# A mixture of experts in 80 passes of two half tiles instead of 96 passes of one tile

**Trace summary.** How to read it: one execution, slowest core, us unless ns; L and a number is a source line. 1 busy time by engine, 2 the same in 40 slices (tenths; PEclk the granted TensorE clock), 3 DMA queues, 4 the chain that set the end, 5 groups by cost and what they waited for, 6 DMA issues and landing times. The chain is left out here.

```text
span 2853.4 us, 30761 instructions
## 1 busy us (share of the span) xinstructions
PE 2519.3 (88%) x9729; PEld 1129.8 (40%) x9730; DVE 1193.1 (42%) x1787; ACT 680.5 (24%) x1307; POOL 836.1 (29%) x876
## 2 busy tenths in 40 slices
PE   4469989989989768998998999797999899999987
PEld 1133343343444324334333433333444455555532
DVE  3846647648530336435523633521400122222237
ACT  1021131130121233263153344232000011111122
POOL 3716317327210323232221322110160122222245
PEclk7579989989989979798989989578999999999998
DMA  7401132041150100001000100005240356565346
GB/s 236 151 0 49 30 111 74 26 133 56 48 162 0 55 16 19 16 1 48 15 1 14 36 1 1 30 1 200 88 188 0 109 183 218 187 205 196 130 126 195
DMA packets 133301, 239.34 MB, mean 84 GB/s; under 512 B 12016, under 2 KB 64368, under 8 KB 133200
## 3 DMA queue, kind: packets, MB, share of 16 engines
q1 hardware_dynamic: 107600, 154.09, 16.7%
q0 software_dynamic: 25600, 83.91, 8.7%
HBM read 223.94 MB, written 88.21 MB: 109 GB/s over the span
## 5 line engine op out<-in xcount | busy, mean ns | idle before, releaser
L383 POOL TENSOR_TENSOR large<-xpT,dbc 128x512 f32<-128x512 f32 x224 | 291.9, 1333 | 86.7 <-DMA dbc<-delta_rows 62.8
L426 DVE TENSOR_TENSOR_SCAN large<-ps,large 128x512 f32<-128x512 f32 x256 | 290.9, 1196 | 36.1 <-POOL large L383 36.1
L2066 PE MATMUL ps_expert<-w_gu,rowsT 128*128 x768 | 267.6, 492 | 8.8 <-DMA w_dn<-in_w_dn 8.4
L911 PE MATMUL ps<-large,x_inT 128*128 128x512 f32 x384 | 196.6, 640 | 11.0 <-SPq L1575 10.1
L1146 DVE TENSOR_TENSOR sq<-sq 128x2048 f32<-128x2048 f32 (+1 forms) x64 | 95.5, 1492 | 226.7 <-POOL sq L1101 226.7
L2086 PE MATMUL ps_expert<-w_dn,hT_exp 96*128 x384 | 180.8, 592 | 0.6 <-DVE hT_exp L2125 0.6
L2066 PEld LDWEIGHTS ps_expert<-w_gu,rowsT 128*128 128x128 f32 x768 | 139.3, 191 | 88.3 <-issue 12.0
L266 PE MATMUL ps<-large,ones_at 128*32 128x512 f32 x512 | 82.1, 718 | 86.0 <-DVE large L426 86.0
L1476 DVE TENSOR_REDUCE most<-ps 128x2 f32<-128x256 f32 (+3 forms) x128 | 103.5, 823 | 126.4 <-PE ps L1258 126.1
L2162 POOL DMA_DIRECT2D expert_out<-y_exp x96 | 52.5, 547 | 354.0 <-ACT y_exp L2140 347.6
L1439 POOL TENSOR_SCALAR_AFFINE_SELECT eT<-eT 128x256 f32<-128x256 f32 x128 | 71.7, 560 | 253.2 <-ACT eT L1394 253.2
(11 more groups left out here) (279 smaller groups left out, 3853.5 us busy)
## 6 DMA issues: line engine op xcount, KB each, us to landing
w_gu<-in_w_gu SPq DMA_DIRECT2D x96, 768.0 KB
w_dn<-in_w_dn SPq DMA_DIRECT2D x96, 384.0 KB
expert_rows<-zeros SPq DMA_DIRECT2D x4, 6144.0 KB, 27.0
rows<-expert_rows POOLq DMA_DIRECT2D x96, 256.0 KB, 3.1
expert_out<-y_exp POOLq DMA_DIRECT2D x96, 256.0 KB, 2.5
dbc<-delta_rows SPq DMA_DIRECT2D x64, 256.0 KB, 3.2
x<-x SPq DMA_DIRECT2D x12, 1024.0 KB, 4.5
x_inT<-in_xT SPq DMA_DIRECT2D x4, 1024.0 KB, 7.1
```

Source lines behind the costliest of these rows:

```text
L383: nc.gpsimd.tensor_tensor(A.u[:, i % RING, :], A.xpT[:, c, :], A.dbc[:, s % DRING, :], ALU.mult).then_inc(sem["product"], 1)
L426: nc.vector.tensor_tensor_scan(A.h[:, i % HRING, :], decay_ps[:, c, s:s + 1].to_broadcast([P, S]), A.u[:, i % RING, :], 0.0, ALU.mult, ALU ...
L911: last = nc.tensor.matmul(st.ps[:, n, :], st.xT_in[:, k, j * P:(j + 1) * P], st.w_qkv[:, k, n * E:(n + 1) * E], start=(k == 0), stop=(k == ...
L2066: last = nc.tensor.matmul(ps[:, 2 + p, 0:2 * INNER], rowsT[:, p, k, :], w_gu[:, bass.ds(at, 1), k, :].rearrange("p a n -> p (a n)"), start ...
```

**Timings so far.**

| what | before |
|---|---|
| median of three runs | 2859.17 us (2858.31 to 2859.22) |
| the profiled execution | 2855.16 us, span 2853.4 us |
| gate/up matmuls, line 2066 | 768, busy 267.6 us |
| down matmuls, line 2086 | 384, busy 180.8 us, 592 ns each |
| TensorE busy from 2500 to 2600 us | 100.00 us of 100.00, granted clock 1.00 |
| ScalarE and VectorE busy there | 18.88 and 27.46 us |
| TensorE's waits for late weights, line 2066 | 8.4 us, 4 times |
| SyncE's queue waiting for the load before, line 2037 | 85.9 us, 32 times, longest 3.8 |

**Reference program.**

```python
shared = silu(x @ ws_gate) * (x @ ws_up) @ ws_down
probs = softmax(x @ router_w)
topw, topi = top_k(probs, 4)
topw = topw / sum(topw)
combine = zeros((T, 32)).at[arange(T)[:, None], topi].add(topw)
g = einsum('th,ehi->eti', x, w_gate)      # h 512, i 192
u = einsum('th,ehi->eti', x, w_up)
hmid = silu(g) * u
routed = einsum('eti,te,eih->th', hmid, combine, w_down)
x = layernorm(x + shared + routed)
```

**Modification.** Experts are padded to half tiles of 64 rows, at most 160 halves, and a pass takes two halves, which may be of different experts: 80 passes. The first half's matmuls use columns 0 to 63 of TensorE and the ring's weights. The second half's use columns 64 to 127 and a copy of its weights: ScalarE copies gate and up (1536 columns) for the next pass behind this pass's silu, VectorE copies down (1024 columns) behind the copy of the transposed hidden rows. The ring has eight slots. SyncE issues four conditional loads in each pass, on four semaphores by half and parity. Expert, slot and whether it is new come packed in one number per pass, which four engines read and take apart. x_last now shares memory with acc.

```diff
-TILES = TOK * TOP // P + EXPERTS
+PART = P // 2
+TILES = (TOK * TOP // PART + EXPERTS) // 2
 SLOTS = TILES * P
-WRING = 4
+WRING = 8
+RING_AT, FRESH_AT, NEXT_AT = 5, 8, 9
...
-                nc.vector.tensor_scalar(need_i[:, 1, :], need_i[:, 0, :], 7, None, ALU.arith_shift_right
+                nc.vector.tensor_scalar(need_i[:, 1, :], need_i[:, 0, :], 6, None, ALU.arith_shift_right
...
+                nc.vector.scalar_tensor_tensor(table[:, 0:1], table_f[:, 0, 1:2], float(1 << NEXT_AT),
+                                               table_f[:, 0, 0:1], ALU.mult, ALU.add).then_inc(sem["table_part"], 1)
...
+        own_gu = sb("own_gu", [P, 2, KC, 2 * INNER])
+        own_dn = sb("own_dn", [P, 2, E])
...
-                    expert = sp.value_load(M.tile_info[0:1, bass.ds(q, 1)], min_val=0, max_val=EXPERTS - 1)
-                    at = sp.value_load(M.ring_at[1:2, bass.ds(q, 1)], min_val=0, max_val=WRING - 1)
-                    fresh = sp.value_load(M.tile_info[2:3, bass.ds(q, 1)], min_val=0, max_val=1)
-                    if later(i, WRING // 2):
-                        sp.wait_ge(sem["y_psum"], q - WRING + 1)
-                    if later(i, 1) or p:
-                        sp.wait_ge(sem["w_loaded"], 32 * (q - 1) + 32)
-                    new = fresh > 0
-                    sp.dma_start(w_gu[:, bass.ds(at, 1), :, :].rearrange("p a k n -> p (a k n)"),
-                                 T["w_gu"][bass.ds(expert, 1), :, :].rearrange("a p n -> p (a n)"), cond=new
-                                 ).then_inc(sem["w_loaded"], 16)
-                    sp.dma_start(w_dn[0:HALF_IN, bass.ds(at, 1), :, :].rearrange("p a k n -> p (a k n)"),
-                                 T["w_dn"][bass.ds(expert, 1), :, :].rearrange("a p n -> p (a n)"), cond=new
-                                 ).then_inc(sem["w_loaded"], 16)
+                    both = sp.value_load(M.tile_info[0:1, bass.ds(q, 1)], min_val=0, max_val=top)
+                    if later(i, WRING // 4):
+                        sp.wait_ge(sem["y_psum"], q - WRING // 2 + 1)
+                    for part in range(2):
+                        one = both // (1 << NEXT_AT) if part else both % (1 << NEXT_AT)
+                        expert, at, new = one % EXPERTS, one // EXPERTS % WRING, one // (EXPERTS * WRING) > 0
+                        if later(i, 1):
+                            sp.wait_ge(w_loaded[part][p], 32 * (i - 1) + 32)
+                        sp.dma_start(w_gu[:, bass.ds(at, 1), :, :].rearrange("p a k n -> p (a k n)"),
+                                     T["w_gu"][bass.ds(expert, 1), :, :].rearrange("a p n -> p (a n)"), cond=new
+                                     ).then_inc(w_loaded[part][p], 16)
...
+                        sp.dma_start(w_dn[0:HALF_IN, bass.ds(at, 1), :, :].rearrange("p a k n -> p (a k n)"),
+                                     T["w_dn"][bass.ds(expert, 1), :, :].rearrange("a p n -> p (a n)"), cond=new
+                                     ).then_inc(w_loaded[part][p], 16)
...
-                    return pe.value_load(M.ring_at[1:2, bass.ds(number(i, p), 1)], min_val=0, max_val=WRING - 1)
+                    both = pe.value_load(M.tile_info[0:1, bass.ds(number(i, p), 1)], min_val=0, max_val=top)
+                    return (both >> RING_AT) & (WRING - 1)
...
-                    pe.wait_ge(sem["w_loaded"], 32 * (number(i, p) + 1))
+                    pe.wait_ge(w_loaded[0][p], 32 * (i + 1))
+                    pe.wait_ge(sem["gu_copied"], number(i, p) + 1)
                     pe.wait_ge(sem["rowT_ready"], number(i, p) + 1)
                     if later(i, 1):
                         pe.wait_ge(sem["h_rows"], number(i, p) - 1)
                     for k in range(KC):
-                        last = nc.tensor.matmul(ps[:, 2 + p, 0:2 * INNER], rowsT[:, p, k, :],
-                                                w_gu[:, bass.ds(at, 1), k, :].rearrange("p a n -> p (a n)"),
-                                                start=(k == 0), stop=(k == KC - 1))
+                        nc.tensor.matmul(ps[0:PART, 2 + p, 0:2 * INNER], rowsT[:, p, k, 0:PART],
+                                         w_gu[:, bass.ds(at, 1), k, :].rearrange("p a n -> p (a n)"),
+                                         start=(k == 0), stop=(k == KC - 1), tile_position=(0, 0))
+                        last = nc.tensor.matmul(ps[PART:P, 2 + p, 0:2 * INNER], rowsT[:, p, k, PART:P],
+                                                own_gu[:, p, k, :], start=(k == 0), stop=(k == KC - 1),
+                                                tile_position=(0, PART))
                     last.then_inc(sem["gu_psum"], 1)
...
+                    pe.wait_ge(sem["dn_copied"], number(i, p) + 1)
                     if later(i, 1):
                         pe.wait_ge(sem["y_ready"], number(i, p) - 1)
                     for c in range(2):
-                        last = nc.tensor.matmul(ps[:, 6 + p, :], hT[:, p, c, :],
-                                                w_dn[0:HALF_IN, bass.ds(at, 1), c, :].rearrange("p a n -> p (a n)"),
-                                                start=(c == 0), stop=(c == 1))
+                        nc.tensor.matmul(ps[0:PART, 6 + p, :], hT[:, p, c, 0:PART],
+                                         w_dn[0:HALF_IN, bass.ds(at, 1), c, :].rearrange("p a n -> p (a n)"),
+                                         start=(c == 0), stop=(c == 1), tile_position=(0, 0))
+                        last = nc.tensor.matmul(ps[PART:P, 6 + p, :], hT[:, p, c, PART:P], own_dn[0:HALF_IN, c, :],
+                                                start=(c == 0), stop=(c == 1), tile_position=(0, PART))
                     last.then_inc(sem["y_psum"], 1)
...
+                def copy_dn(i, p):
+                    both = dve.value_load(M.tile_info[0:1, bass.ds(number(i, p), 1)], min_val=0, max_val=top)
+                    at = (both >> (NEXT_AT + RING_AT)) & (WRING - 1)
+                    if later(i, 1) or p:
+                        dve.wait_ge(sem["y_psum"], number(i, p))
+                    dve.wait_ge(w_loaded[0][p], 32 * (i + 1))
+                    dve.wait_ge(w_loaded[1][p], 32 * (i + 1))
+                    nc.vector.tensor_copy(own_dn[0:HALF_IN, :, :].rearrange("p c n -> p (c n)"),
+                                          w_dn[0:HALF_IN, bass.ds(at, 1), :, :].rearrange("p a c n -> p (a c n)")
+                                          ).then_inc(sem["dn_copied"], 1)
...
+                    copy_dn(i, p)
...
+                def copy_gu(i, p):
+                    both = act.value_load(M.tile_info[0:1, bass.ds(number(i, p), 1)], min_val=0, max_val=top)
+                    at = (both >> (NEXT_AT + RING_AT)) & (WRING - 1)
+                    if later(i, 1):
+                        act.wait_ge(sem["gu_psum"], number(i, p) - 1)
+                    act.wait_ge(w_loaded[0][p], 32 * (i + 1))
+                    act.wait_ge(w_loaded[1][p], 32 * (i + 1))
+                    nc.scalar.activation(own_gu[:, p, :, :].rearrange("p k n -> p (k n)"),
+                                         w_gu[:, bass.ds(at, 1), :, :].rearrange("p a k n -> p (a k n)"), ACT.Copy
+                                         ).then_inc(sem["gu_copied"], 1)
...
+                    if after(i, p, 1):
+                        copy_gu(*after(i, p, 1))
                     if after(i, p, -1):
                         out_rows(*after(i, p, -1))
+                copy_gu(0, 0)
...
-        M.x_last = held("x_last", [P, NT, E])
+        M.x_last = M.acc[:, TT - NT:TT, :]
```

More of the change, by code:

```diff
@@ L1698, in dispatch_pass @@
         iota = sb("iota", [P, EXPERTS])
-        tile_no = sb("tile_no", [P, 3])
+        tile_no = sb("tile_no", [P, 4])
         ident = sb("ident_d", [P, P])
@@ L1723, in dispatch_pass @@
         base = sb("base", [P, EXPERTS])
-        passed = sb("passed", [P, 4, EXPERTS])
-        sums = sb("passed_sums", [P, 4])
+        passed = sb("passed", [P, 6, EXPERTS])
+        sums = sb("passed_sums", [P, 6])
+        table_i = sb("table_i", [P, 4, 2], I32)
+        table_f = sb("table_f", [P, 3, 2])
         table = sb("table", [P, 4])
@@ L1790, in _ @@
                 down(0, 1)
-                pe.wait_ge(sem["table_part"], 3)
-                pe.wait_ge(sem["passed_sum"], 4)
+                pe.wait_ge(sem["table_part"], 2)
                 nc.tensor.transpose(ps[0:4, 3, 0:P], table[:, :], ident[:, :]).then_inc(sem["table_psum"], 1)
@@ L1894, in _ @@
                 dve.wait_ge(sem["step_ready"], 9)
-                nc.vector.tensor_scalar(need_f[:, :], count[:, 0, TT - 1, :], float(P - 1), None, ALU.add
+                nc.vector.tensor_scalar(need_f[:, :], count[:, 0, TT - 1, :], float(PART - 1), None, ALU.add
                                         ).then_inc(sem["tiles_real"], 1)
@@ L1912, in _ @@
                 dve.wait_ge(sem["starts_ready"], 1)
-                nc.vector.tensor_scalar(base[:, :], starts[:, :], float(P), None, ALU.mult).then_inc(sem["base_ready"], 1)
```

(39 more changed lines are left out.)

**Forecast.** The prediction took TensorE to bound the mixture stage, so passes times its time for one: 2859 - 80 (fewer passes) + 24 (column changes) + 6 (copy, late loads, first copy) = 2809, rounded to 2810 us, range 2786 to 2840.

**Effect.** Run time stayed within half a per cent, down by 0.47%.

The kernel takes 2844.84 us (median of 5 runs, 2841.82 to 2848.94), a ratio of 0.9953 to the kernel before (95% interval 0.9939 to 0.9968): 14 us faster, where 49 were forecast. 2844.84 lies outside the stated range of 2786 to 2840 us.

What follows compares the result with a forecast made beforehand.

Steps and rivals of the forecast that it cites:

- Fewer passes: Mixture stage: 16 of 96 passes removed at 4.98 us of TensorE's time each, 80 us off.
- Two half tiles in the time of one: Mixture-stage matmuls: column tiles run side by side, so two halves cost about what one whole tile does.
- The change between whole and half columns: TensorE in each mixture pass: one pair of changes, an estimated 0.3 us, +24 us in all.
- The copy on ScalarE: ScalarE's 1536-column copy, estimated 1.5 us, begins after the silu and must end before the next gate/up.
- It just fits, with perhaps 0.1 us lost in some passes: Silu and copy on ScalarE from 2503.49 reach about 2505.4 with gaps; gate/up started at 2505.59.
- the term of 6 us for the copy, late loads and the first pass: Mixture stage: copy's small losses, a few more late loads and the first copy ahead of the first pass, +6 us together.
- The forecast's strongest way to the other side: Copy, register reads and late second loads don't fit; pass grows past 5.98 us, say 6.2, giving 2877 us; slower 0.10.
- Late weights: Mixture-stage weights needed about 2 us earlier, so a few more late loads, within the +6 us; before, 8.4 us in all.

**Why the prediction was wrong.**

**The main cause.** Of the gain of 16 fewer passes, 47 us were lost to a register read on ScalarE in the wrong place. Behind each silu ScalarE read the next pass's packed number from memory into a register, checked its bounds, took it apart and only then began its copy of 1536 columns: the copy began 0.83 us after the silu's end on average (57.8 us in 70 passes), up to 1.3. TensorE needs the copy for the next gate/up and waited for it in 74 of 80 passes, so a pass took 5.86 us instead of the 5.26 that its own work needs. The waits add up to 47.1 us, of which 6.4 at the start of the stage are the first load of weights and not this cause. With the read and its check moved ahead of the silu and nothing else changed, the gap was 0.05 to 0.11 us where no weights were late, a pass 5.26 us, and the kernel took 2797.79 us instead of 2844.84. With the gap left and the copy cut to 32 columns, which leaves out most of the second half's weights, it took 2800.63 us. Two different cuts of the same chain give the same floor.

**Fewer passes: right.** The forecast took off 16 passes of 4.98 us, 80 us. At the floor of 5.26 us a pass the sum is 2859 - 80 + 80 x 0.28 = 2801 us, and the two cuts measured 2798 and 2801 us.

**Two half tiles in the time of one: right.** The prediction read it from four quarter-width column tiles of an earlier stage. In the changed kernel the halves' matmuls start 0.01 us apart, and gate/up to down takes 2.62 us, against 2.58 to 2.60 us for whole tiles. The Trainium skill, in "TensorEngine Tiling (Array Packing)", section "Key Properties", says that different tiles can execute weight loads and matmuls in parallel; the trace agrees, as the halves' weight loads, 0.14 us each, also start 0.01 us apart.

**The change between whole and half columns: right.** It was put at 0.3 us for a pair in each pass. The old kernel with only its matmuls split into halves, still 96 passes and without copies, took 2881.26 us beside 2858.17, with 5.26 us for a pass instead of 4.98: 0.28 us by the trace, 0.24 by the times (23.1 / 96). The same section of the Trainium skill says that a change of tiling mode drains TensorE; the trace agrees in so far as the transposes start 0.52 us behind the last down matmul where 0.43 us was the rule, and gate/up 0.31 us behind the hidden rows' transposes where it was 0.22. The drain itself isn't shown.

**The copy on ScalarE: its length right, its place wrong.** 1.5 us were estimated for the copy, and 1.48 measured. But the step that failed is "It just fits, with perhaps 0.1 us lost in some passes". It gave silu and copy 1.9 us from the silu's start to the copy's end, with small gaps, and nothing for the way from the copy's end to gate/up. They took 2.49 us (2503.23 to 2505.72), 0.67 of it the gap, and another 0.33 us passed before gate/up started. In the forecast's sum it is the term of 6 us for the copy, late loads and the first pass that missed: the late copy alone cost (5.86 - 5.26) x 80 = 48 us, and 2859 - 80 + 22 + 48 gives 2849 us, where 2845 were measured. The forecast's strongest way to the other side had named the register reads, and put the break-even at 5.98 us for a pass; the kernel came within 0.12 us of it.

**Late weights: small, as forecast.** The profile puts only 0.8 us of TensorE's waits down to weights, where the old kernel had 8.4, but the two figures don't compare. 5.7 of the 8.4 us were the first load at the start of the stage, and in the changed kernel that wait, now 6.4 us, is put down to the copy, which had waited for the same load. Behind the start the old kernel lost 2.7 us to late weights, and ScalarE's copies lost none from 2290 to 2700 us. With the register read moved ahead, where a pass is shorter, ScalarE waited four times behind the start, 3.9 us in all. The ring of eight slots and the four semaphores did not cost what the change gained.

**What to carry to other kernels.**

When an engine's new work has to fit into a window of another engine, lay the whole chain against it: not the operation's length alone, but the register reads and address work ahead of it and the handoff behind it. A register read belongs where its engine waits anyway; here the same read and check cost 47 us behind the silu and nothing ahead of it. Where an edit is meant to move register work, look at the built program: here the shift and the mask stayed where their result is used. An idle gap that the trace puts down to issue, on an engine 39% busy, can be the thing that sets the pass.

**What the runs showed of the hardware.**

- ScalarE's read of one number from memory into a register (TENSOR_LOAD) took 0.27 to 0.31 us in 42 of the 70 passes from 2290 to 2700 us, and 0.35 to 0.91 us in the other 28. The gap ahead of the copy followed it: 0.66 to 0.74 us in the 42, and 0.79 to 1.32 in the 28. Why some reads take longer is left open. In the first and last passes of the stage, whose indices are constants, the read took 0.27 to 0.28 us and the gap was 0.51 to 0.53.
- The check of the number's bounds took 0.15 us, and from the read's end to the next other instruction 0.26 to 0.27 us passed.
- ScalarE's register instructions ran while its silu of 0.33 us was still running. With the read and its check moved away, the shift, mask, address and semaphore waits that stayed fitted into the silu's time, and the copy began 0.05 to 0.11 us behind it.
- ScalarE copied 128 x 1536 f32 from SBUF to SBUF in 1.48 us, and VectorE 96 x 1024 in 0.69 us.
